# A GRU and a transformer block on eight cores: first transfers on two queues, an earlier place for a wait, and another place for the last v products

**Profile.** One profiled execution on the slowest core, in us unless ns is written; L12 is line 12 of the kernel. 1 busy time (PEld: TensorE's weight loads), 2 busy tenths in 40 slices (PEclk: granted clock), 3 DMA queues, 4 the chain that ended last, 5 costly groups with the idle time before them and its releaser, 6 DMA issues.

```text
span 550.6 us, 18654 instructions; the slowest of 8 cores (547.7 to 550.6 us)
## 1 busy us (share of the span) xinstructions
PE 535.3 (97%) x7716; PEld 468.2 (85%) x7716; DVE 320.7 (58%) x1003; ACT 252.2 (46%) x824; POOL 58.2 (11%) x118
## 2 busy tenths in 40 slices
PE   7979999999989999998999999999999999999997
PEld 7968888888887888887989888888888999998886
DVE  5446666667767766655246676238337677774224
ACT  4635555555554555555434525414434127565210
POOL 0000001110111002100000000000001562000051
PEclk9999999999999999999999999999999989999999
DMA  7951313001533211110052533323231102260002
GB/s 185 306 166 29 110 31 110 4 23 42 170 104 98 80 61 42 40 43 1 8 146 81 153 106 130 90 58 109 84 97 39 58 2 78 79 190 1 0 2 76
DMA packets 24485, 44.53 MB, mean 81 GB/s; under 512 B 3664, under 2 KB 4944, under 8 KB 24400
## 3 DMA queue, kind: packets, MB, share of 16 engines
q1 hardware_dynamic: 24400, 43.33, 26.7%
HBM read 42.27 MB, written 1.05 MB: 79 GB/s over the span
## 4 chain that ended last, share of the span: by engine, by line
PE 52%; DVE 1%; issue 1%; ACT 0%; POOL 0%; DVEq 0%; POOLq 0%
PE ps_u L971 45%; PE ps_gates_odd L1158 2%; PE ps_gates_even L1129 2%; PE ps_gates_even L1139 1%; PE ps_gates_odd L1096 1%; DVE normed_lo L510 0%; PE ps_ln L1184 0%; PE ps_gates_odd L1184 0%; PE ps_ln L1191 0%; PE ps_gates_odd L1191 0%; DVE ps_u L918 0%; DVE y L921 0%; PE ps_gates_even L1184 0%; PE ps_gates_even L1191 0%; DVE ln_centered L507 0%
## 5 line engine op out<-in xcount | busy, mean ns | idle before, releaser
L870 DVE TENSOR_TENSOR w_lo<-raw,w_hi 128x512 fp32r<-128x512 f32 x96 | 66.1, 698 | 53.7 <-ACT w_hi L694 52.6
L1096 PE MATMUL ps_gates_even<-whh,h 128*32 128x192 f32 x2048 | 91.2, 329 | 5.0 <-DMA whh<-in_whh 2.6
L1096 PE MATMUL ps_gates_odd<-whh,h 128*32 128x192 f32 x2048 | 90.7, 329 | 3.4 <-DVE h L846 3.3
L1096 PEld LDWEIGHTS ps_gates_even<-whh,h 128*32 128x32 f32 x2048 | 77.6, 138 | 16.5 <-DVE h L846 8.4
L1096 PEld LDWEIGHTS ps_gates_odd<-whh,h 128*32 128x32 f32 x2048 | 78.0, 138 | 15.3 <-DVE h L846 10.0
L675 ACT ACTIVATE rz<-rz_turned 128x32 f32<-128x32 f32 x128 | 30.6, 239 | 99.6 <-DVE rz_turned L822 92.1
L694 ACT CAST w_hi<-raw 128x512 fp32r<-128x512 f32 x96 | 57.3, 618 | 1.4 <-PE ps_u L971 1.4
L971 PE MATMUL ps_u<-normed_hi,w_hi 128*128 128x256 f32 (+1 forms) x252 | 52.6, 331 | 0.6 <-DVE normed_lo L510 0.5
L971 PE MATMUL ps_u<-normed_hi,w_lo 128*128 128x256 f32 (+1 forms) x252 | 51.0, 324 | 0.0
L971 PE MATMUL ps_u<-normed_lo,w_hi 128*128 128x256 f32 (+1 forms) x252 | 50.8, 323 | 0.0
L605 POOL TENSOR_TENSOR residual<-xT,h 128x32 f32<-128x32 f32 x64 | 22.3, 349 | 212.9 <-DVE h L846 212.9
(11 more groups left out here) (146 smaller groups left out, 786.3 us busy)
## 6 DMA issues: line engine op xcount, KB each, us to landing
raw<-in_w SPq DMA_DIRECT2D x32, 256.0 KB, 2.8
raw<-in_ada SPq DMA_DIRECT2D x24, 256.0 KB, 4.0
raw<-in_wq SPq DMA_DIRECT2D x21, 256.0 KB, 3.1
raw<-in_wk SPq DMA_DIRECT2D x20, 256.0 KB, 3.1
raw<-in_wv SPq DMA_DIRECT2D x16, 256.0 KB, 2.6
raw<-in_wo SPq DMA_DIRECT2D x16, 256.0 KB, 3.4
wih<-in_wih SPq DMA_DIRECT2D x12, 256.0 KB, 6.7
whh<-in_whh SPq DMA_DIRECT2D x4, 768.0 KB, 12.5
```

What stands on the lines that cost most here:

```text
L870: nc.vector.tensor_tensor(piece(w)[1][:], src, piece(w)[0][:].bitcast(F32), ALU.subtract).then_inc(s_w_lo, 1)
L1096: last = nc.tensor.matmul(ps_gates[s // ROWS % 2][j * QUARTER:(j + 1) * QUARTER, x2], h[s % ROWS][:, k // 2, :, k % 2, 1], whh[:, k, j, x2 ...
```

**Timings so far.**

| what | value |
|---|---|
| time before, median of 3 | 553.54 us (552.53 to 554.55) |
| the profiled execution, its own time | 552.41 us |
| its span on the slowest core (core 3) | 550.6 us |
| spans of the eight cores | 547.7 to 550.6 us |
| mean granted TensorE clock of the cores | 0.997 to 1.000 |
| PE busy | 535.3 us, 97% |
| DVE / ACT / POOL busy | 320.7 (58%) / 252.2 (46%) / 58.2 us (11%) |
| PE waits for the recurrent weights | 2.6 us, once |
| PE waits for the state h | 5.7 us, 14 times |

**Computes.**

```python
def _L0_cond_ref(initial_state, inputs, W_ih, W_hh, b_ih, b_hh):        # a GRU over 64 steps
    def cell(h, x):
        gi = x @ W_ih + b_ih
        gh = h @ W_hh + b_hh
        i_r, i_z, i_n = jnp.split(gi, 3, axis=-1)
        h_r, h_z, h_n = jnp.split(gh, 3, axis=-1)
        r = jax.nn.sigmoid(i_r + h_r)
        z = jax.nn.sigmoid(i_z + h_z)
        n = jnp.tanh(i_n + r * h_n)
        h_new = (1.0 - z) * n + z * h
        return (h_new, h_new)
    _, hs = jax.lax.scan(cell, initial_state, jnp.swapaxes(inputs, 0, 1))
    return jnp.swapaxes(hs, 0, 1)

def _L1_cond_ref(x, timestep_embed, ...):                                # a conditioned transformer block
    ada = (timestep_embed @ ada_w + ada_b)[:, None, :]
    shift1, scale1, gate1, shift2, scale2, gate2 = jnp.split(ada, 6, axis=-1)
    x1 = _ln(x) * (1.0 + scale1) + shift1
    qkv = (x1 @ qkv_w + qkv_b).reshape(Bc, Tc, 3, H, DH)
    q, k, v = (qkv[:, :, 0], qkv[:, :, 1], qkv[:, :, 2])
    attn = jax.nn.softmax(jnp.einsum('bthd,bshd->bhts', q, k) * DH ** (-0.5), axis=-1)
    attn_out = jnp.einsum('bhts,bshd->bthd', attn, v).reshape(Bc, Tc, INNER) @ out_w + out_b
    x = x + gate1 * attn_out
    x2 = _ln(x) * (1.0 + scale2) + shift2
    h = jax.nn.gelu(x2 @ ffn_w1 + ffn_b1, approximate=False)
    return x + gate2 * (h @ ffn_w2 + ffn_b2)

x = x + _L0_cond_ref(cond_2048, x, ...)      # x: (64, 64, 512), cond: (64, 512), W_ih and W_hh: (512, 1536)
x = x + _L1_cond_ref(x, cond_2048, ...)      # 16 heads of 128, MLP width 2048
```

**Change tried.** Four things. ScalarE's queue, not SyncE's, issues the two early halves of x, the two GRU biases and the condition, before ScalarE's first activation; SyncE issues the twelve input weight blocks in a row, without its wait for the first half of x, and then the recurrent weights. TensorE awaits the seeds of the next four steps at the end of the step before them, not at the head of the first of them. One warm-up matmul less is done (8 for 9). In the last group of heads the v products (with their evictions) stand behind one unit of the output projection and the norm's variance products, where they stood ahead of the variance products.

```diff
--- before.py
+++ after.py
@@ -26,7 +26,7 @@
 W_SLOTS = 16
 BANKS = 3
 SLOT = 16
-WARM = 9
+WARM = 8
 ROWS = 4
 SEEDED = 6 * QUARTER
 EARLY = T // 2
@@ -171,7 +171,8 @@
               ("PV", q, 0), ("at", q, 0)]
     after += outs_first[1:] + residual("fold", 0) + [("T", q, 1)] + outs(q, FIRST) + residual("twice", 0)
     after += late_outs[:1]
-    after += norm_beside(0, [[("PV", q, 1), ("at", q, 1)], late_outs[1:3], late_outs[3:] + residual("fold", 1) + last_late_outs[:1]])
+    after += norm_beside(0, [late_outs[1:2], [("PV", q, 1), ("at", q, 1)] + late_outs[2:3],
+                             late_outs[3:] + residual("fold", 1) + last_late_outs[:1]])
     after += last_late_outs[1:] + residual("twice", 1)
     first_half = hidden(0, FIRST) + hidden(1, FIRST) + ffn_outs(0, FIRST)
     after += first_half[:1] + list(norm_beside(1, [first_half[1:4], first_half[4:6], first_half[6:9]])) + first_half[9:]
@@ -541,16 +542,8 @@
                     src = DATA[what][4 * q + i]
                 sp.dma_start(to, src).then_inc(s, 16)
 
-            for n in range(2):
-                sp.dma_start(xT[:, 2 * n:2 * n + 2, 0:EARLY], x[:, 2 * n:2 * n + 2, 0:EARLY]).then_inc(s_x[n], 16)
-            load(aside[0])
-            sp.wait_ge(s_x[0], 16)
-            load(aside[1])
-            for n, src in (("b_ih", b_ih), ("b_hh", b_hh)):
-                sp.dma_start(cols[n][:], src).then_inc(s_cols, 16)
-            for ld in aside[2:]:
+            for ld in aside:
                 load(ld)
-            sp.dma_start(condT[:], cond).then_inc(s_cond, 16)
             for k in range(KC):
                 sp.dma_start(whh[:, k], whh_d[:, k]).then_inc(s_whh[k], 16)
             sp.dma_start(xT[:, :, EARLY:], x[:, :, EARLY:]).then_inc(s_x[2], 16)
@@ -642,6 +635,11 @@
         @block.scalar
         def _(act):
 
+            for n in range(2):
+                act.dma_start(xT[:, 2 * n:2 * n + 2, 0:EARLY], x[:, 2 * n:2 * n + 2, 0:EARLY]).then_inc(s_x[n], 16)
+            for n, src in (("b_ih", b_ih), ("b_hh", b_hh)):
+                act.dma_start(cols[n][:], src).then_inc(s_cols, 16)
+            act.dma_start(condT[:], cond).then_inc(s_cond, 16)
             act.wait_ge(s_fill, 5)
             nc.scalar.activation(warm[:], eps[:], ACT.Sigmoid)
 
@@ -1098,10 +1096,8 @@
                                                         skip_group_check=True)
                         return last
 
-                    if s % ROWS == 0:
-                        pe.wait_ge(s_seed, 2 * (s // ROWS + 1))
-
                     if s == 0:
+                        pe.wait_ge(s_seed, 2)
                         pe.wait_ge(s_h0, 1)
                     wait(pe, s_h[0], s)
                     products_of(0, (0, 1))
@@ -1110,6 +1106,8 @@
                     wait(pe, s_h[1], s)
                     products_of(0, (2, 3)).then_inc(s_gate[0], 1)
                     products_of(1, (1, 2, 3)).then_inc(s_gate[1], 1)
+                    if s % ROWS == ROWS - 1 and s + 1 < T:
+                        pe.wait_ge(s_seed, 2 * ((s + 1) // ROWS + 1))
                 elif what == "S":
                     _, q, m = st
                     n = place[st]
```

**After the run.** New time over old: 1.0015, so close to no change.

| what | before | after |
|---|---|---|
| median of 20 runs each, same chip | 553.25 us | 554.14 us |
| ratio after / before | | 1.0015 (95%: 1.0008 to 1.0022) |
| span of the profiled execution, slowest core | 550.6 us | 552.2 us |
| mean span of its eight cores | 548.6 us | 551.4 us |
| mean granted clock of the cores | 0.997 to 1.000 | 0.989 to 0.994 |

What follows compares the result with a forecast made beforehand. TensorE, busy for 97% of the span, was taken to set the time. Gains of 1.2 + 0.9 + 1.1 = 3.2 us of 553.5 gave 550.4 us, range 548.0 to 553.0.

Steps and rivals of the forecast that it cites:

- The start: Before the recurrence: x on a second queue and unbroken weight issues give back idle DMA time, about 1.2 us.
- The prediction's own account of the other side: At the start: weight blocks crowd out x, projections start 2 us later, clock fall moves; 555.5 us; slower by over 0.3%: 0.06.
- The seed waits: Recurrence: weight load after the new state waits an extra 0.06 us in seeded steps; 15 steps, 0.9 us gained.
- The last v products: 440 to 448 us: an out-projection unit between small products makes the clock fall rarer; 1.1 of 1.7 us for slowest core.
- One warm-up product less: Before the projections: doing one warm-up product less costs nothing.

Runs made afterwards that it cites:

- the transfer part alone: Kernel before with only x, biases and condition moved to ScalarE's queue and SyncE's early wait removed; 1.0025 of before (1.0006 to 1.0044).

**Why the prediction was wrong.**

**The main cause.** The change made TensorE start its first projections later and then run them slowly. Without SyncE's wait, the weight blocks of 256 KB went out one after another beside x, and all of them share the same transfer engines. From 3 to 9 us, on the slowest core, the weights' queue moved 0.83 MB and x's queue, on which x had been issued at 0.74 us, 0.51 MB. There the conversion of x's second half began at 10.66 us instead of 7.02 us. A smaller part of this delay arose at the very start: in the mean of the cores x's first packet moved at 3.1 us instead of 1.9 us. TensorE had finished its warm-up products by then and idled 4.9 us. Its clock fell to 0.50, which is 1.2 GHz, from 12 to 16 us. Over the eight cores the first projection started 2.3 us later and the projections took 2.7 us longer. Two runs show the two links. With SyncE's wait for the first half of x put back, and x still on ScalarE's queue, x was converted by 7.34 us, the projections started at 7.5 us in the mean, and the kernel took 0.9973 of before (0.9953 to 0.9993). Its start was then as long as before and no shorter (step 4 of the recurrence began at 42.1 us against 42.2 us), as TensorE waited 1.65 us in the mean for the recurrent weights. With 20 warm-up products instead of 8, the projections started as late as in the changed kernel, but the clock stayed at 1.00 and they took 17.6 us instead of 20.5 (19.4 in a second profile of the changed kernel, without the 0.81 told of below); 0.9971 of before (0.9955 to 0.9988).

The Trainium skill, page "DMA: Bandwidth & Descriptors", section "Queues, rings and completion order", says that SyncE's and ScalarE's queues each have a ring on the same 16 engines and that an engine goes round its queues packet by packet. The traces agree: from 3 to 9 us both queues moved packets at once (x's queue took 0.47 and then 0.40 of the engines' time, the weights' 0.31 and then 0.54), and x was late with many weight blocks beside it and in time with one.

**Step by step.**

*The start (x on a second queue, and weight blocks issued without a stop, so that the recurrent weights land sooner), forecast as a gain of 1.2 us: this step failed, in its sign.* It went wrong three times.

- It took the idle share of the transfer engines from 3 to 9 us, 1.1 us by its own sum, as time that could be given back to the recurrent weights, and put it down to SyncE's early wait. But 0.7 us of it lay between 6 and 9 us, when that wait was over and SyncE issued block after block (from 5.91 us on). The engines did become busier (0.94 from 6 to 9 us, before 0.78), but SyncE's issues slowed down: one took 0.68 us in the median and up to 2.7 us, before 0.43 and up to 0.8 us, and all twelve took 11.8 us. The last recurrent weights were issued at 14.1 us in both kernels and took at most 16.3 and 16.4 us to land. They landed at the same time, 30.4 and 30.5 us.
- It said that x might land a little later and that the wait ahead of the recurrence would absorb it. That wait was worth 1.35 us in the mean of the cores and 2.6 us on the slowest. The delay of the projections' end was 2.3 + 2.7 = 5.0 us. The wait did vanish, and steps 0 to 3 with it took 14.9 us instead of 15.9 us, which left a loss of 4.0 us up to step 4 (1.8 us in a second profile of the changed kernel).
- It did not ask what TensorE's clock does in a longer idle time, though the kernel before showed it: its core 0 idled 1.5 us ahead of the projections, fell to 0.50 from 12 to 14 us, and began the recurrence 2.4 us after core 3. Not every such idle time does it: core 4 of the same profile idled 1.7 us and kept its clock. In the two profiles of the changed kernel, with 1.6 to 4.9 us of idle time, all sixteen cores fell.

The prediction's own account of the other side, weights crowding out x and TensorE starting 2 us later, is what came, at a smaller size than it said (1.0015 of before, where its 555.5 us are 1.0035). It had put 0.06 on a loss of over 0.3% and 0.21 on a time within 0.3%, where the result lies; the error of judgment was to hold the gain at the start for the likely case.

*The seed waits (TensorE awaits the seeds at the end of the step before, not ahead of the new state's products), forecast as 0.9 us: right.* The weight load after a new state waited 0.35 us in a seeded step before and 0.29 us after, as in any other step. Steps 4 to 63 took 211.3 us before and 210.3 us after, and 210.2 to 210.4 us in five other profiles with the moved wait. That is 0.9 to 1.1 us for the fourteen waits in that stretch.

*The last v products, forecast as 1.1 us: this term was mis-sized.* Moving them was to keep the clock from falling near 440 us. That stretch of low clock was real, but two cores of eight had it in one execution. With these products moved alone the kernel took 1.0003 of before (0.9989 to 1.0018), at most 0.6 us of gain, and everything behind the recurrence took 294.7 us, as it did in a kernel with the old order whose clock stayed up. A loss that some cores have in some executions was counted as if the slowest core had it in most.

*One warm-up product less, forecast as free: right.* With nine the changed kernel took 0.9994 of before (0.9982 to 1.0007), with eight 0.9999 (0.9988 to 1.0009), both measured together.

**The sum, and where measurements differ.** The changed kernel with the transfers of before took 0.9965 of before (0.9941 to 0.9988), the transfer part alone 1.0025 (1.0006 to 1.0044). The two nearly cancel, and in a later measurement the whole change gave 0.9999 (0.9988 to 1.0009). Of the forecast 3.2 us about 1 us came, from the seed waits, and the start took it back. The first measurement gave 1.0015 (1.0008 to 1.0022), and its profile has what the later one lacks: from about 23 us to between 32 and 39 us all eight cores have a granted clock of 0.81, between the levels of 1.2 and 2.4 GHz. Against the later profile the projections took 20.5 us instead of 19.4 us, and steps 0 to 3 took 14.9 us instead of 14.3 us, 1.7 us together. The Trainium skill, page "TensorE: Matmul & The Clock Gate", section "Seeing it yourself", describes such a state, 13/16 of the clock, as a peak-current limit on a whole die once three of its cores run dense matmuls. The trace agrees in the level and in that the cores of a die show it together. It ended after the dense projections had (these ended at 30 to 32 us). But the dense products from 260 to 550 us ran at 1.00 on all eight cores in the same profile, and none of the eight other profiles shows the state at all. What sets it off here is open: no run told whether the idle time and the joint late start of the cores lead to it.

**What to carry to other kernels.**

A wait in the queue that issues transfers can be doing a job: it holds back data that is needed later while the data that is needed first comes in. Before removing one, or before moving the first data to a second queue, ask what will be in flight beside it, since a queue of its own gave it no precedence here. If the first data must be late, keep TensorE busy until it is there: twelve more warm-up products shortened the projections from 19.4 or 20.5 us to 17.6 us. Where the slowest core sets the time, a clock fall that meets only some cores still counts: these products left the mean span of the cores at that of the kernel before, 548.3 us, and took the slowest core from 550.2 to 548.9 us. And a wait that is always satisfied is not free on a loop from state to state; moved behind the products of the step before, each gave back 0.07 us.

**What the runs showed of the hardware.**

- SyncE's twelve issues of 256 KB, without a wait between them and with x on the other queue, took 11.8 us (median of one 0.68 us, longest 2.7 us); ten took 5.6 us before (median of all twelve 0.43 us, longest 0.8 us). Issuing earlier did not queue the later transfers earlier.
- x, issued at 0.74 us on core 3 in both kernels, moved its first packet at 1.9 us in the mean of the cores from SyncE's queue, and at 3.0 to 3.1 us from ScalarE's in six profiles. No run tells whether the queue or the weight blocks on the other one caused this.
- The rows give a granted clock of 1.00 from 3 to 6 us, but the warm-up products took 527 ns each there and 326 ns each from 6.0 us on (core 3 of the changed kernel). The clock of the rows is to be trusted only behind that.
- TensorE's clock fell to 0.50 after some waits of 1.3 to 4.9 us and not after others of up to 2.6 us.
- The granted clock was 0.81 on all eight cores from 23 us on for 9 to 15 us in one profile of the changed kernel, and at no time in another profile of the same kernel.
